# Graph attention layer: the adjacency leaves the logits and enters as a factor, and GpSimd makes the guard's operand

## The chip, the core and the metric

The kernel runs on one core of a Trainium2 chip. The metric is the device time of one execution in microseconds (us). Three executions of the kernel before were timed: 784.53, 782.66 and 786.05 us, median 784.53.

## What is computed

One transformer layer over 64 graphs of 128 nodes, width 256, 8 heads of 32, all in float32 at the interface:

```
normed = layernorm(hidden)
q, k, v = normed @ Wq + bq, normed @ Wk + bk, normed @ Wv + bv        # 8 heads
logits  = q @ k.T / sqrt(32) + (2 * adj - 1)                          # adj: 64 x 128 x 128
weights = softmax(logits) * (0.25 + 0.75 * adj)
weights = weights / max(sum(weights), 1e-6)
hidden  = hidden + (weights @ v) @ Wo + bo
out     = hidden + gelu(layernorm(hidden) @ Wf1 + bf1) @ Wf2 + bf2
```

Because of the maximum with 1e-6, the kernel needs two sums over each row: the sum of the weighted exponentials, and 1e-6 times the plain softmax denominator ("the guard"). The larger of the two divides the result.

## The kernel before, in words

**Stages.** The 64 graphs are worked in 16 units of 4. The first half of the kernel (up to about 430 us) is attention, all 16 units; the second half is the feed-forward part, again 16 units. Each engine has one queue written out by hand, and the loops run over two units at a time, since buffers alternate by unit. Within a unit each engine steps over j = 0 to 3 (graph b = 4u + j), and into these steps are woven the "pieces" of later units (normalised input transposed, adjacency transposed, q, k, v), by the table AHEAD (line 226): at j = 0 the pieces 5 and 6 (k) of the next unit, at j = 1 the pieces 7 and 8 (v) of the next unit, at j = 2 the pieces 0 and 1 (transposes) of the unit after it, at j = 3 its pieces 2 (adjacency) and 3 and 4 (q).

**One graph b in the kernel before.** TensorE (`logits`, from line 685) writes the transposed logits of 8 heads to two banks: per bank one 512-column matmul that adds 2 x adjacency (line 694, moving operand `two_ident`, weights `adj_hi`), four matmuls of stacked q and k (line 699), and, when VectorE has the row maxima of rough logits (`maximum`, line 961), eight matmuls that subtract them (line 703). ScalarE takes the exponential twice: `exponent` (line 493) to `e32` in float32, and `guard` (line 498) to `e_guard` in bfloat16 with log(1e-6) as bias. VectorE multiplies `e32` by the unit's `weight` (`weighted`, line 971, 128x1024 float32, both inputs in SBUF). ScalarE rounds the product to `p_hi` (line 482), and the rest `p_lo` is subtracted by GpSimd for j = 0, 1, 3 (line 366) and by VectorE for j = 2 (line 979, both inputs in SBUF). Then TensorE mixes the values (`mix_values`, line 707) from `p_hi`, `p_lo` and `e_guard`. TensorE's order in step j is: logits(b), rough logits(b+1), mixed values(b-1), then projection or transposes, then the pieces. It starts logits(b) only when guard(b-1) is done (line 689), and mixed values(b-1) only when `guard_ready` and `p_lo_ready` have come (lines 709, 710).

**Once per unit.** The adjacency is copied to float16 (`adj_hi`, line 433), transposed, copied to `adjT` (line 429), split (line 440), and mapped to 0.25 + 0.75 adj (`mix`, line 441). GpSimd subtracts the split (`adj_rest`, line 358), ScalarE takes its exponential (line 446), and GpSimd multiplies it with `mix` to `weight` (line 353).

**The queue of GpSimd in a unit** (line 376): p_lo of j = 0; the four small operations of `inv_std` (lines 335 to 341); adj_rest; p_lo of j = 1; weight of the next unit; p_lo of j = 3; then the bias added to `hid` (line 346, 128x1024 float32).

**The queue of ScalarE in step j** (line 533): exponent; at j = 2 two normalised rows (line 416); guard; at j = 1 one normalised row, which waits for GpSimd's `inv_std` (`offset_ready`, line 412); at j = 3 the exponential of line 446 and piece 2; p_hi; at j = 1 and 3 the attended values rounded (line 486); the pieces; at j = 1 the last normalised row.

**The queue of VectorE in step j** (line 1046): weighted(b); denominator(b-1), maximum(b+1), reciprocal, attended(b-1); at j = 2 p_lo; residual or att_part; the pieces; at j = 3 the statistics of a later unit.

Of the kernel before, what the change touches and what calls it, by code (L numbers as in the profile page):

```python
# [41 lines left out]
def gnn_layer(nc, x, adj, Wq, bq, Wk, bk, Wv, bv, Wo, bo, g1, b1, g2, b2, Wf1, bf1, Wf2, bf2, out):  # L42
# [16 lines left out]
    EXP_SCALE = 1.0 / (WS * WS)  # L59
    assert N == P and T == 512 and UNITS % 2 == 0  # L60

    ctx = ExitStack()
    with ctx:
# [23 lines left out]
        two_ident = sb("two_ident", [P, P], F16)  # L87
        ones_col = sb("ones_col", [P, 2], BF16)
        log_guard = sb("log_guard", [P, 1])
# [12 lines left out]
        adj_hi = [sb(f"adj_hi{p}", [P, U, P], F16) for p in range(2)]  # L102

        adjT = sb("adjT", [P, U * P])
        adjT_hi = sb("adjT_hi", [P, U * P], F16)
        adj_rest = sb("adj_rest", [P, U * P])
        rest_exp = sb("rest_exp", [P, U * P])
        mix = sb("mix", [P, U * P])
        quarter = sb("quarter", [P, 1])
        weight = [sb(f"weight{p}", [P, U, P]) for p in range(2)]  # L110
# [67 lines left out]
        adj_hi_ready = sem("adj_hi_ready")  # L178
        adjT_ready = sem("adjT_ready")
        mix_ready = sem("mix_ready")  # L180
        rest_ready = sem("rest_ready")
        rest_exp_ready = sem("rest_exp_ready")
# [57 lines left out]
        def _(sp):  # L240
# [42 lines left out]
            sp.wait_ge(adj_hi_ready, 1)  # L283
# [6 lines left out]
            def unit(u, par, load=True, ahead=True):  # L290
                if ahead:
                    sp.wait_ge(adj_hi_ready, u + 2)
# [27 lines left out]
        def _(pool):  # L320
# [28 lines left out]
            def weight_of(u, par):  # L349
                pool.wait_ge(rest_exp_ready, u + 1)  # L350
                if not (isinstance(u, int) and u < 2):
                    pool.wait_ge(p_ready, u * U - U)
                pool.tensor_tensor(weight[par][:, :, :].rearrange("p b q -> p (b q)"), mix[:, :], rest_exp[:, :],  # L353
                                   ALU.mult).then_inc(weight_ready, 1)

            def adjacency_rest(u):
                pool.wait_ge(mix_ready, u + 1)
                pool.tensor_tensor(adj_rest[:, :], adjT[:, :], adjT_hi[:, :], ALU.subtract)\
                    .then_inc(rest_ready, 1)
# [12 lines left out]
            adjacency_rest(0)  # L372
# [3 lines left out]
            def unit(u, par, nxt=True, ahead=True):  # L376
                part_of_p(u, 0)
                if nxt:
                    inv_std(u + 2)
                    adjacency_rest(u + 1)  # L380
                part_of_p(u, 1)
                if nxt:
                    weight_of(u + 1, 1 - par)
                part_of_p(u, 3)
                if ahead:
                    add_bias(u + 2, u + 2, bo_row)
                elif nxt:
                    add_bias(0, UNITS, bf2_row)
# [16 lines left out]
        def _(act):  # L405
# [25 lines left out]
            def adjacency_hi(u, par):  # L431

                act.activation(adj_hi[par][:, :, :].rearrange("p b k -> p (b k)"),
                               adj_sb[:, :, :].rearrange("p b k -> p (b k)"), ACT.Copy).then_inc(adj_hi_ready, 1)

            def adjacency_parts(u):
                if not (isinstance(u, int) and u == 0):
                    act.wait_ge(weight_ready, u)
                act.wait_ge(adjT_ready, u + 1)
                act.activation(adjT_hi[:, :], adjT[:, :], ACT.Copy)  # L440
                act.activation(mix[:, :], adjT[:, :], ACT.Identity, bias=quarter[:, :], scale=0.75)\
                    .then_inc(mix_ready, 1)

            def adjacency_rest(u):
                act.wait_ge(rest_ready, u + 1)
                act.activation(rest_exp[:, :], adj_rest[:, :], ACT.Exp, scale=2.0).then_inc(rest_exp_ready, 1)  # L446
# [16 lines left out]
            def piece(u, par, k):  # L463
                if k < 2:
                    norm_hi(u, k, front_bank(par, k))
                elif k == 2:
                    adjacency(u, par)
                elif k < 7:
                    qk_part(u, par, k - 3)
                    if k == 5:  # L470
                        adjacency_hi(u, par)
                    if k == 6:
                        adjacency_parts(u)
                else:
                    val_part(u, par, k - 7)
# [50 lines left out]
            adjacency_rest(0)  # L526
# [6 lines left out]
            def unit(u, par, first=False, last=2):  # L533
                for j in range(U):
# [60 lines left out]
        def _(pe):  # L595
# [38 lines left out]
            def piece(u, par, k):  # L634
# [11 lines left out]
                elif k < 7:  # L646
# [3 lines left out]
                    elif m == 1:  # L650
                        pe.wait_ge(adjT_ready, u + 1)
# [33 lines left out]
            def logits(u, j, par):  # L685

                b = u * U + j
                if not (isinstance(b, int) and b == 0):
                    pe.wait_ge(guard_ready, b)
                if j == 0:  # L690
                    pe.wait_ge(adj_hi_ready, u + 1)
                tok = slice(j * P, (j + 1) * P)
                for c in range(DC):
                    pe.matmul(logit[:, c * HC * P:(c + 1) * HC * P].rearrange("p (r q) -> p r q", q=P),  # L694
                              adj_hi[par][:, j, :], two_ident[:, :].unsqueeze(1).to_broadcast([P, HC, P]),
                              start=True, stop=False)
                    for r in range(HC):
                        h = c * HC + r
                        pe.matmul(logit[:, h * P:(h + 1) * P], stack[0:3 * HD, par, 1, c, r, tok],  # L699
                                  stack[0:3 * HD, par, 0, c, r, tok], start=False, stop=False)  # L700
                pe.wait_ge(shift_ready, b + 1)
                for h in range(H):
                    mm = pe.matmul(logit[:, h * P:(h + 1) * P], shift[:, h:h + 1].to_broadcast([P, P]),  # L703
                                   ident_bf[:, :], start=False, stop=(h % HC == HC - 1))
# [156 lines left out]
        def _(dve):  # L861
            dve.memset(quarter[:, :], 0.25)
            dve.memset(log_guard[:, :], math.log(GUARD))
            dve.memset(ones_col[:, :], 1.0)
# [5 lines left out]
            dve.tensor_scalar(two_ident[:, :], ident[:, :], 2.0 / EXP_SCALE, None, ALU.mult)  # L870
# [299 lines left out]
```

## Time and profile before

| what | us |
|---|---|
| median of the three runs (lowest, highest) | 784.53 (782.66, 786.05) |
| span of the profiled execution, first to last instruction | 783.3 |
| TensorE busy | 746.4 |
| ScalarE busy | 570.9 |
| VectorE busy | 527.4 |
| GpSimd busy | 296.6 |

No device time is listed for the profiled execution apart from its span; what lies around the span is taken from the median, 1.2 us. A busy time is the union of an engine's instructions. Two instructions of an engine may overlap a little in the records, so in a chain of instructions on one engine the distance between starts is the better cost. The recorded time of an instruction includes time in which it had been issued but was held up.

### The profile page before, as it was taken

The numbers are of one execution on the slowest core, as the hardware profiler recorded it, in microseconds if no ns is written. First come the engines' busy times: TensorE is split into PE (matmuls) and PEld (weight loads), VectorE is DVE, ScalarE is ACT, GpSimd is POOL, SyncE is SP. The second block draws the span as 40 slices with busy tenths as digits, with TensorE's granted clock in tenths as the row PEclk, the third lists the DMA queues.
The fourth block names the chain that finished last, engine by engine and source line by source line (L and its number), as shares of the span: only waits on it lengthen the run. The fifth ranks groups of instructions, "written<-read, shape, count | busy, mean of one in ns | idle before, by whom it ended". The sixth has DMA issues, their size and how long they took to land.

```text
span 783.3 us, 20786 instructions
## 1 busy us (share of the span) xinstructions
PE 746.4 (95%) x7732; PEld 554.9 (71%) x7732; DVE 527.4 (67%) x1008; ACT 570.9 (73%) x860; POOL 296.6 (38%) x250
## 2 busy tenths in 40 slices
PE   5789999999999999999988999999999999999998
PEld 4557778777787777877776666667777666666775
DVE  4679998899988999889987544444444444444432
ACT  4678898888988889888896666555556666655553
POOL 1435445755557545575464221221222222121120
PEclk9799999999999999999999999999999999999999
DMA  8442343333333333433220000000000000000000
GB/s 238 106 107 76 104 108 96 99 87 94 107 99 98 85 96 105 103 95 86 65 72 2 1 28 27 27 27 27 27 26 15 19 21 27 27 27 27 27 28 28
DMA packets 61853, 50.12 MB, mean 64 GB/s; under 512 B 9984, under 2 KB 61568, under 8 KB 61824
## 3 DMA queue, kind: packets, MB, share of 16 engines
q1 hardware_dynamic: 60736, 48.67, 22.8%
q10 hardware_dynamic: 1088, 1.05, 0.4%
q8 instruction: 20, 0.33, 0.2%
q14 instruction: 9, 0.07, 0.0%
HBM read 16.13 MB, written 8.39 MB: 31 GB/s over the span
## 4 chain that ended last, share of the span: by engine, by line
PE 90%; DVE 3%; ACT 3%; issue 2%; DMA 1%; SPq 0%; DVEq 0%; ACTq 0%
PE front L624 16%; PE mixed L819 11%; PE back L819 11%; PE logit L624 11%; PE rough L624 10%; PE back L624 5%; PE mixed L624 5%; PE logit L703 4%; PE front L631 3%; PE rough L681 3%; PE logit L699 3%; PE logit L694 3%; PE back L734 2%; PE mixed L723 1%; PE front L644 1%
## 5 line engine op out<-in xcount | busy, mean ns | idle before, releaser
L1101 DVE TENSOR_TENSOR stack<-stack 128x512 f16<-128x512 f32 x128 | 88.2, 690 | 74.4 <-ACT stack L575 74.4
L366 POOL TENSOR_TENSOR scratch<-scratch 128x1024 f16<-128x1024 f32 x48 | 102.2, 2130 | 61.8 <-ACT scratch L482 61.1
L572 ACT ACTIVATE stack<-rough,bias_folded 128x512 f32<-128x512 f32 x64 | 43.7, 683 | 91.2 <-PE rough L624 91.2
L971 DVE TENSOR_TENSOR scratch<-scratch,weight 128x1024 f32<-128x1024 f32 x64 | 83.0, 1297 | 33.7 <-ACT scratch L493 29.8
L819 PE MATMUL mixed<-wf_hi,stack 128*128 128x256 f16 x512 | 87.2, 273 | 0.0
L819 PE MATMUL back<-wf_hi,stack 128*128 128x256 f16 x512 | 86.5, 273 | 0.0
L335 POOL TENSOR_TENSOR minus_mean<-mv,minus_one 128x4 f32<-128x4 f32 x32 | 6.3, 197 | 210.1 <-DVE mv L884 210.1
L482 ACT ACTIVATE scratch<-scratch 128x1024 f16<-128x1024 f32 x64 | 67.6, 1056 | 24.7 <-DVE scratch L971 24.7
L931 DVE TENSOR_TENSOR nT_lo<-front,nT_hi 128x512 f16<-128x512 f32 x64 | 41.1, 683 | 65.5 <-ACT nT_hi L423 65.5
L575 ACT ACTIVATE stack<-stack 128x512 f16<-128x512 f32 x128 | 80.6, 630 | 4.1
L493 ACT ACTIVATE scratch<-logit 128x1024 f32<-128x1024 f32 x64 | 65.5, 1024 | 21.9 <-PE logit L703 21.7
L961 DVE TENSOR_REDUCE shift<-rough 128x8 bf16<-128x1024 f32 x64 | 77.5, 1211 | 0.1
L353 POOL TENSOR_TENSOR weight<-mix,rest_exp 128x512 f32<-128x512 f32 x16 | 27.9, 1741 | 117.3 <-ACT rest_exp L446 117.3
L498 ACT ACTIVATE scratch<-logit,log_guard 128x1024 bf16<-128x1024 f32 x64 | 71.3, 1113 | 0.0
L819 PE MATMUL mixed<-wf_lo,stack 128*128 128x256 f16 x256 | 69.8, 273 | 0.0
L819 PE MATMUL back<-wf_lo,stack 128*128 128x256 f16 x256 | 69.8, 273 | 0.0
L416 ACT ACTIVATE nrm<-hid,offset,rstd 128x256 f32 (+1 forms) x128 | 69.3, 590 | 0.0
L423 ACT ACTIVATE nT_hi<-front 128x512 f16<-128x512 f32 x64 | 34.8, 595 | 38.9 <-PE front L631 38.8
L346 POOL TENSOR_TENSOR hid<-hid,bf_row 128x1024 f32 (+1 forms) x16 | 38.6, 2412 | 61.7 <-ACT nrm L416 61.7
L624 PE MATMUL mixed<-v_hi,scratch 128*128 128x33 f16 x1024 | 48.5, 178 | 14.0 <-issue 14.0
L624 PEld LDWEIGHTS mixed<-v_hi,scratch 128*128 128x128 f16 x1024 | 44.5, 96 | 18.5 <-issue 17.0
L819 PEld LDWEIGHTS mixed<-wf_hi,stack 128*128 128x128 f16 x512 | 50.0, 98 | 9.8 <-DVE stack L1101 2.5
(135 smaller groups left out, 2101.0 us busy)
## 6 DMA issues: line engine op xcount, KB each, us to landing
stack<-qT SPq DMA_DIRECT2D x192, 64.0 KB, 2.0
stack<-kT SPq DMA_DIRECT2D x192, 64.0 KB, 2.1
hid<-in_x SPq DMA_DIRECT2D x16, 512.0 KB, 3.5
out<-hid SPq DMA_DIRECT2D x32, 256.0 KB, 2.2
adj_sb<-in_adj SPq DMA_DIRECT2D x16, 256.0 KB, 3.1
scratch<-in_L_gnn_Wf SPq DMA_DIRECT2D x2, 1024.0 KB, 8.4
scratch<-in_L_gnn_Wq ACTq DMA_DIRECT2D x1, 256.0 KB, 4.1
scratch<-in_L_gnn_Wk ACTq DMA_DIRECT2D x1, 256.0 KB, 6.1
```

The source lines that it names most:

```text
L366: pool.tensor_tensor(p_lo[j % 2], p32[j % 2], p_hi[j % 2], ALU.subtract).then_inc(p_lo_ready, 1)
L416: ins = act.activation(nrm[:, j, :], hid[:, bass.ds(u * U + j, 1), :].rearrange("p a n -> p (a n)"), ACT.Identity, bias=offset[:, j:j + 1] ...
L482: act.activation(p_hi[s], p32[s], ACT.Copy).then_inc(p_hi_ready, 1)
L493: act.activation(e32[s], logit[:, :], ACT.Exp, scale=EXP_SCALE).then_inc(exp_ready, 1)
L498: act.activation(e_guard[s], logit[:, :], ACT.Exp, bias=log_guard[:, :], scale=EXP_SCALE)\
L572: act.activation(h32[:, f % 4, :], hbank[f % 4], ACT.Gelu, bias=bias_folded[:, 4 + f:5 + f], scale=1.0 / WS).then_inc(gelu_done, 1)
L575: act.activation(h_hi[:, f, :], h32[:, f % 4, :], ACT.Copy).then_inc(h_hi_ready, 1)
L624: mm = pe.matmul(dst, lhs, rhs, start=(n == 0), stop=(n == len(pairs) - 1))
L819: mm = pe.matmul(obank[m][:, jj * D:(jj + 1) * D], lhs, rhs, start=(f == 0 and n == 0), stop=(f == FC - 1 and n == 2))
L961: dve.tensor_reduce(shift[:, :], rough[:, :].rearrange("p (h k) -> p h k", k=P), AX.X, ALU.max, negate=True).then_inc(shift_ready, 1)
L971: dve.tensor_tensor(p32[j % 2].rearrange("p (h q) -> p h q", q=P), e32[j % 2].rearrange("p (h q) -> p h q", q=P), graph(weight[par], j), A ...
L1101: dve.tensor_tensor(h_lo[:, f, :], h32[:, f % 4, :], h_hi[:, f, :], ALU.subtract)\
```

## The change

The factor exp(2 adj) is taken out of the logits and multiplied into the weights, which now hold (0.25 + 0.75 adj) x exp(2 adj). ScalarE makes exp(2 adj) once per unit (`boost`, 128x512 float32). Line 694's matmuls, `adj_hi`, `adjT`, the split and `adj_rest` go. The guard's operand is no longer a second exponential on ScalarE: GpSimd multiplies `e32` with `boost` for each graph (128x1024, float32 inputs in SBUF, bfloat16 out). TensorE's logits(b) now wait for `exp_ready` of b-1 instead of `guard_ready`. SyncE's load of the next adjacency waits for the transpose (`adj_T`) instead of `adj_hi`. `exponent` waits also for GpSimd's guard of two graphs before.

```diff
@@ gpsimd @@
-                pool.wait_ge(rest_exp_ready, u + 1)
+                pool.wait_ge(boost_ready, u + 1)
...
-            def adjacency_rest(u):
-                pool.wait_ge(mix_ready, u + 1)
-                pool.tensor_tensor(adj_rest[:, :], adjT[:, :], adjT_hi[:, :], ALU.subtract)\
-                    .then_inc(rest_ready, 1)
+            def guard(u, j, par):
+                b = u * U + j
+                pool.wait_ge(exp_ready, b + 1)
+                if not (isinstance(b, int) and b < 2):
+                    pool.wait_ge(mixed_done, b - 1)
+                pool.tensor_tensor(e_guard[j % 2].rearrange("p (h q) -> p h q", q=P),
+                                   e32[j % 2].rearrange("p (h q) -> p h q", q=P),
+                                   graph(boost[par], j), ALU.mult).then_inc(guard_ready, 1)
...
             def unit(u, par, nxt=True, ahead=True):
+                guard(u, 0, par)
                 part_of_p(u, 0)
                 if nxt:
                     inv_std(u + 2)
-                    adjacency_rest(u + 1)
+                guard(u, 1, par)
                 part_of_p(u, 1)
+                guard(u, 2, par)
                 if nxt:
                     weight_of(u + 1, 1 - par)
+                guard(u, 3, par)
                 part_of_p(u, 3)
@@ scalar @@
             def adjacency(u, par):
                 act.wait_ge(adj_T, u + 1)
-                if not (isinstance(u, int) and u == 0):
-                    act.wait_ge(rest_ready, u)
-                act.activation(adjT[:, :], front_bank(par, 2)[:, :], ACT.Copy).then_inc(adjT_ready, 1)
...
+                if not (isinstance(u, int) and u < 2):
+                    act.wait_ge(weight_ready, u - 1)
+                act.activation(mix[par][:, :], front_bank(par, 2)[:, :], ACT.Identity, bias=quarter[:, :],
+                               scale=0.75 * KEEP).then_inc(mix_ready, 1)
+
+            def adjacency_boost(u, par):
+
+                act.wait_ge(mix_ready, u + 1)
+                if not (isinstance(u, int) and u < 2):
+                    act.wait_ge(guard_ready, u * U - U)
+                act.activation(boost[par][:, :, :].rearrange("p b q -> p (b q)"), mix[par][:, :], ACT.Exp,
+                               bias=unmix[:, :], scale=2.0 / (0.75 * KEEP)).then_inc(boost_ready, 1)
...
                     act.wait_ge(p_ready, b - 1)
+                    act.wait_ge(guard_ready, b - 1)
                 act.activation(e32[s], logit[:, :], ACT.Exp, scale=EXP_SCALE).then_inc(exp_ready, 1)
-
-            def guard(b, s):
-                if not (isinstance(b, int) and b < 2):
-                    act.wait_ge(mixed_done, b - 1)
-                act.activation(e_guard[s], logit[:, :], ACT.Exp, bias=log_guard[:, :], scale=EXP_SCALE)\
-                    .then_inc(guard_ready, 1)
...
-                    guard(b, j % 2)
                     if j == 1 and last > 0:
                         normalise(u + 2 if last > 1 else 0, u + 2, (0,))
-                    if j == 3 and last > 0:
-                        adjacency_rest(u + 1)
+                    if j == 2 and last > 0:
+                        adjacency_boost(u + 1, 1 - par)
@@ tensor @@
-                    pe.wait_ge(guard_ready, b)
-                if j == 0:
-                    pe.wait_ge(adj_hi_ready, u + 1)
+                    pe.wait_ge(exp_ready, b)
                 tok = slice(j * P, (j + 1) * P)
                 for c in range(DC):
-                    pe.matmul(logit[:, c * HC * P:(c + 1) * HC * P].rearrange("p (r q) -> p r q", q=P),
-                              adj_hi[par][:, j, :], two_ident[:, :].unsqueeze(1).to_broadcast([P, HC, P]),
-                              start=True, stop=False)
                     for r in range(HC):
                         h = c * HC + r
                         pe.matmul(logit[:, h * P:(h + 1) * P], stack[0:3 * HD, par, 1, c, r, tok],
-                                  stack[0:3 * HD, par, 0, c, r, tok], start=False, stop=False)
+                                  stack[0:3 * HD, par, 0, c, r, tok], start=(r == 0), stop=False,
+                                  skip_group_check=True)
```

The guard's factor 1e-6 is now split between a constant 2^-20 in `ones_col` and a scale of `mix` and `quarter`; these are constants and cost nothing.

## Rows read from the trace of the kernel before

**Rows 1.** The page, part 1: busy us, share of the span, instructions.

```profile
PE 746.4 (95%) x7732; PEld 554.9 (71%) x7732; DVE 527.4 (67%) x1008; ACT 570.9 (73%) x860; POOL 296.6 (38%) x250
```

**Rows 2.** Busy times of one unit's stretch, 24.42 us, with granted clock and DMA.

```profile
core 0: us, PE busy (x) PEld busy (x) DVE busy (x) ACT busy (x) POOL busy (x), PEclk, DMA share, GB/s
200.00:224.42 24.42, 23.77 (x331) 19.06 (x329) 22.17 (x42) 21.94 (x32) 14.15 (x12) 1.00 0.36 97
```

**Rows 3.** The page, part 4: the chain that ended last, by engine.

```profile
PE 90%; DVE 3%; ACT 3%; issue 2%; DMA 1%; SPq 0%; DVEq 0%; ACTq 0%
```

**Rows 4.** Groups by shape, whole span: busy us, mean ns, idle time before them.

```profile
L694 PE MATMUL logit<-two_ident,adj_hi 128*128 128x512 f16 x128 | 48.7, 381 | 0.0
L498 ACT ACTIVATE scratch<-logit,log_guard 128x1024 bf16<-128x1024 f32 x64 | 71.3, 1113 | 0.0
L440 ACT ACTIVATE adjT_hi<-adjT 128x512 f16<-128x512 f32 x16 | 10.0, 624 | 0.0
```

**Rows 5.** Timeline of TensorE: start, us, instruction; from j = 2 of one unit on.

```profile
203.00 0.38 PE L694 MATMUL logit<-two_ident,adj_hi 128*128 128x512 f16 x1
203.22 0.39 PE L699 MATMUL logit<-stack 96*128 96x128 f16 x4
...
209.92 0.18 PE L624 MATMUL mixed<-v_hi,scratch 128*128 128x33 f16 x1 [0.65 <-issue]
```

**Rows 6.** Timeline of GpSimd, j = 3 of one unit to j = 1 of the next.

```profile
213.91 2.13 POOL L366 TENSOR_TENSOR scratch<-scratch 128x1024 f16<-128x1024 f32 x1
215.99 2.36 POOL L346 TENSOR_TENSOR hid<-hid,bo_row 128x1024 f32 x1
220.61 2.13 POOL L366 TENSOR_TENSOR scratch<-scratch 128x1024 f16<-128x1024 f32 x1 [2.25 <-ACT scratch L482]
222.70 0.20 POOL L335 TENSOR_TENSOR minus_mean<-mv,minus_one 128x4 f32<-128x4 f32 x1
...
224.38 2.14 POOL L358 TENSOR_TENSOR adj_rest<-adjT,adjT_hi 128x512 f32<-128x512 f32 x1
226.76 2.13 POOL L366 TENSOR_TENSOR scratch<-scratch 128x1024 f16<-128x1024 f32 x1 [0.24 <-ACT scratch L482]
```

**Rows 7.** Timeline of VectorE: its two-input operations around the same unit.

```profile
208.59 1.23 DVE L979 TENSOR_TENSOR scratch<-scratch 128x1024 f16<-128x1024 f32 x1
...
211.53 1.21 DVE L971 TENSOR_TENSOR scratch<-scratch,weight 128x1024 f32<-128x1024 f32 x1
...
218.06 1.38 DVE L971 TENSOR_TENSOR scratch<-scratch,weight 128x1024 f32<-128x1024 f32 x1 [0.31 <-DVE bn L878]
...
224.28 1.23 DVE L971 TENSOR_TENSOR scratch<-scratch,weight 128x1024 f32<-128x1024 f32 x1 [0.88 <-ACT scratch L493]
```

**Rows 8.** Timelines of GpSimd and VectorE at 52.6 us.

```profile
52.61 1.15 POOL L358 TENSOR_TENSOR adj_rest<-adjT,adjT_hi 128x512 f32<-128x512 f32 x1
...
52.72 2.12 DVE L971 TENSOR_TENSOR scratch<-scratch,weight 128x1024 f32<-128x1024 f32 x1 [1.29 <-ACT scratch L493]
```

**Rows 9.** Timelines of GpSimd and VectorE at 409 to 414 us.

```profile
408.98 2.13 POOL L366 TENSOR_TENSOR scratch<-scratch 128x1024 f16<-128x1024 f32 x1
411.06 3.33 POOL L346 TENSOR_TENSOR hid<-hid,bf_row 128x1024 f32<-128x1024 f32 x1
...
410.74 1.45 DVE L971 TENSOR_TENSOR scratch<-scratch,weight 128x1024 f32<-128x1024 f32 x1 [0.61 <-ACT scratch L493]
```

**Rows 10.** Timeline of ScalarE, j = 1 to the exponent of j = 2.

```profile
224.13 1.12 ACT L498 ACTIVATE scratch<-logit,log_guard 128x1024 bf16<-128x1024 f32 x1
225.13 0.61 ACT L416 ACTIVATE nrm<-hid,offset,rstd 128x256 f32 x1
225.62 1.06 ACT L482 ACTIVATE scratch<-scratch 128x1024 f16<-128x1024 f32 x1
...
228.11 0.59 ACT L416 ACTIVATE nrm<-hid,offset,rstd 128x256 f32 x1
228.95 1.02 ACT L493 ACTIVATE scratch<-logit 128x1024 f32<-128x1024 f32 x1 [0.25 <-PE logit L703]
```

More of the change, by code:

```diff
@@ L59, in gnn_layer @@
     EXP_SCALE = 1.0 / (WS * WS)
+    GUARD_UNIT = 2.0 ** -20
+    KEEP = GUARD_UNIT / GUARD
     assert N == P and T == 512 and UNITS % 2 == 0
@@ L101, in gnn_layer @@
         adj_sb = sb("adj_sb", [P, U, P])
[L102 to L108, printed above, removed]
+        mix = [sb(f"mix{p}", [P, U * P]) for p in range(2)]
+        boost = [sb(f"boost{p}", [P, U, P]) for p in range(2)]
         quarter = sb("quarter", [P, 1])
+        unmix = sb("unmix", [P, 1])
         weight = [sb(f"weight{p}", [P, U, P]) for p in range(2)]
@@ L177, in gnn_layer @@
         adj_T = sem("adj_T")
-        adj_hi_ready = sem("adj_hi_ready")
-        adjT_ready = sem("adjT_ready")
         mix_ready = sem("mix_ready")
-        rest_ready = sem("rest_ready")
-        rest_exp_ready = sem("rest_exp_ready")
+        boost_ready = sem("boost_ready")
         weight_ready = sem("weight_ready")
@@ L282, in _ @@
             stack_up(0, 0, 0)
-            sp.wait_ge(adj_hi_ready, 1)
+            sp.wait_ge(adj_T, 1)
             load_adj(1)
@@ L291, in unit @@
                 if ahead:
-                    sp.wait_ge(adj_hi_ready, u + 2)
+                    sp.wait_ge(adj_T, u + 2)
                     load_adj(u + 2)
@@ L349, in weight_of @@
             def weight_of(u, par):
-                pool.wait_ge(rest_exp_ready, u + 1)
+                pool.wait_ge(boost_ready, u + 1)
                 if not (isinstance(u, int) and u < 2):
                     pool.wait_ge(p_ready, u * U - U)
-                pool.tensor_tensor(weight[par][:, :, :].rearrange("p b q -> p (b q)"), mix[:, :], rest_exp[:, :],
-                                   ALU.mult).then_inc(weight_ready, 1)
-            def adjacency_rest(u):
-                pool.wait_ge(mix_ready, u + 1)
-                pool.tensor_tensor(adj_rest[:, :], adjT[:, :], adjT_hi[:, :], ALU.subtract)\
-                    .then_inc(rest_ready, 1)
+                pool.tensor_tensor(weight[par][:, :, :].rearrange("p b q -> p (b q)"), mix[par][:, :],
+                                   boost[par][:, :, :].rearrange("p b q -> p (b q)"), ALU.mult)\
+                    .then_inc(weight_ready, 1)
+            def guard(u, j, par):
[6 more added lines that the diff above has]
+                                   graph(boost[par], j), ALU.mult).then_inc(guard_ready, 1)
             def part_of_p(u, j):
@@ L371, in _ @@
             add_bias(0, 0, bo_row)
-            adjacency_rest(0)
             weight_of(0, 0)
@@ L426, in adjacency @@
                 act.wait_ge(adj_T, u + 1)
-                if not (isinstance(u, int) and u == 0):
-                    act.wait_ge(rest_ready, u)
-                act.activation(adjT[:, :], front_bank(par, 2)[:, :], ACT.Copy).then_inc(adjT_ready, 1)
[L431 to L446, printed above, removed]
+                if not (isinstance(u, int) and u < 2):
[8 more added lines that the diff above has]
+                               bias=unmix[:, :], scale=2.0 / (0.75 * KEEP)).then_inc(boost_ready, 1)
             def qk_part(u, par, m):
@@ L469, in piece @@
                     qk_part(u, par, k - 3)
[L470 to L473, printed above, removed]
                 else:
@@ L525, in _ @@
             normalise(1, 1, range(U))
-            adjacency_rest(0)
+            adjacency_boost(0, 0)
             for k in range(3):
@@ L650, in piece @@
                     elif m == 1:
-                        pe.wait_ge(adjT_ready, u + 1)
+                        pe.wait_ge(mix_ready, u + 1)
                     else:
@@ L703, in logits @@
                     mm = pe.matmul(logit[:, h * P:(h + 1) * P], shift[:, h:h + 1].to_broadcast([P, P]),
-                                   ident_bf[:, :], start=False, stop=(h % HC == HC - 1))
+                                   ident_bf[:, :], start=False, stop=(h % HC == HC - 1), skip_group_check=True)
                 mm.then_inc(logit_done, 1)
@@ L861, in _ @@
         def _(dve):
-            dve.memset(quarter[:, :], 0.25)
-            dve.memset(log_guard[:, :], math.log(GUARD))
-            dve.memset(ones_col[:, :], 1.0)
+            dve.memset(quarter[:, :], 0.25 * KEEP)
+            dve.memset(unmix[:, :], -2.0 / 3.0)
+            dve.memset(ones_col[:, :], GUARD_UNIT)
             for p in range(2):
@@ L869, in _ @@
             dve.tensor_copy(ident_bf[:, :], ident[:, :])
-            dve.tensor_scalar(two_ident[:, :], ident[:, :], 2.0 / EXP_SCALE, None, ALU.mult)
             dve.wait_ge(consts_set, 1)
```

2 lines of the change are left out of this document (removed).

## The prediction

> **What bounds the kernel now.** I read the page's busy shares first [rows 1]: TensorE is at 95% of the span, GpSimd at 38%. That invites the reading that TensorE bounds everything and GpSimd has room. A mean over both halves of the kernel says little, though, and the change touches only attention. So the second view is the busy time of one attention unit, 24.42 us [rows 2]: TensorE 23.77, VectorE 22.17, ScalarE 21.94, GpSimd 14.15, at the full granted clock (1.00, the 2.4 GHz level). The reader is to see two things. TensorE leads, but VectorE is only 1.6 us behind, so a gain on TensorE is worth at most about 2 us a unit before VectorE is the bound. And GpSimd, called idle by the page, works 14.15 of 24.42 us. The chain that ended last is 90% TensorE [rows 3]. The third view, TensorE's timeline, shows its one clear gap in the unit: 0.65 us at j = 3 before the mixed values [rows 5], which start 0.10 after VectorE's p_lo ends at 209.82 [rows 7].
>
> The fourth view decides my forecast: GpSimd's and VectorE's timelines side by side. At 52.61 GpSimd starts a 128x512 operation that takes 1.15; VectorE's weighted product starts at 52.72 and takes 2.12 instead of 1.22, ending 1.08 after GpSimd's end [rows 7, 8]. In steady state the order is reversed: the product starts at 224.28 and ends at 225.51, and the same GpSimd operation, started at 224.38, takes 2.14 and ends at 226.52, 1.01 after it [rows 6, 7]. So an operation of VectorE with both inputs in SBUF and an operation of GpSimd don't run together: the one that starts second stands until the first is done, and then saves 0.14 us of its own start-up. At 410.74 the product stands behind p_lo (end 411.11), and it then goes ahead of GpSimd's next operation: it ends at 412.19 = 411.11 + 1.08, and the bias addition, 2.36 alone, takes 3.33 [rows 6, 9]. The product at 218.06 ends at 219.44, 1.09 after the bias addition's end at 218.35 [rows 6, 7]: same thing.
>
> **The change part by part.**
>
> *Removed from TensorE.* 8 matmuls of line 694 a unit, 128 in all. Their distance to the next start is 0.22 us [rows 5], so 1.75 us a unit, 28 us in all (the 381 ns mean [rows 4] overlaps its neighbours). If nothing else stood in the way this would be the whole promise of the change: 24.42 down to 22.7 us a unit.
>
> *Removed from ScalarE.* 64 guard exponentials of 1.113 us, 71 us, and of the five adjacency operations of a unit (one is the 0.62 us of line 440) three go [rows 4]. ScalarE falls from 21.94 to about 16 us a unit. It isn't the bound, so I cost this at nothing by itself; what it hid comes below.
>
> *Moved waits.* Logits(b) wait for the exponential instead of the guard, 1.1 us earlier; now that wait mostly doesn't bind, so 0. SyncE's adjacency load starts earlier, nothing waits for it: 0. The buffers of mix and boost are doubled, and their waits look back a unit: 0.
>
> *Added to GpSimd.* 4 guards a unit, less adj_rest. The trace has no such operation. Nearest is p_lo, 128x1024, two float32 inputs, a two-byte output: 2.13 us, 2.08 from start to next start [rows 6]. The dearer bound is the bias addition with its repeated input and float32 output, 2.36 [rows 6]. Nothing of this width on GpSimd is cheaper than 2.13. I take 2.13, since inputs and output size match, and keep 2.36 for the range. The Trainium skill (GPSIMD Engine Reference, Elementwise — side-by-side cycle accounting) puts a two-input operation at about 2.6 cycles per element at 1.2 GHz, 2.22 us here as an estimate. By that figure the four guards would cost 0.4 us a unit more than by the row, some 6 us in all; I keep the row.
>
> GpSimd then issues 4 x 2.08 + 3 x 2.08 + 2.31 (bias) + 1.15 (weight) + 1.68 (inv_std, 222.70 to 224.38 [rows 6]) = 19.70 us a unit. VectorE's four products and its one p_lo hold both off for 5 x 1.08 = 5.40. Together 25.10, or 24.4 if each of five blocked starts saves its 0.14. **That is already the present period**, with GpSimd never idle. The 1.75 us of TensorE can't be gained, unless the two engines stop excluding each other.
>
> *What is late next.* The guard and the weighted product of a graph are released by the same exponential, so they meet every time. With both engines idle VectorE starts first (about 0.03 us after the exponential) and the guard stands 1.2 us; with VectorE late, the guard takes 2.1 us ahead of the product, and p_hi, p_lo and the mixed values shift with it. I followed the waits around one unit. The longest loop, starting where GpSimd's p_lo of j = 0 ends, is:
>
> - product of j = 1 behind it 1.08; inv_std 1.68 (2.76)
> - ScalarE at j = 1: the first normalised row waits for inv_std. Before, the guard exponential filled that time (224.13, then the row at 225.13 [rows 10]). From this row to the end of the last one (228.70) 3.58, and 0.03 to start, holding p_hi, two roundings and v (6.37); exponent of j = 2, 1.02 (7.39)
> - product of j = 2, VectorE first, 1.25 (8.64); guard of j = 2 behind it 1.99 (10.63)
> - VectorE's p_lo behind that 1.08; weight behind that 1.01 (12.72); guard of j = 3, 2.08 (14.80); product behind it 1.08 (15.88)
> - p_hi 1.09, p_lo of j = 3, 2.15 (19.12), bias addition 2.31 (21.43), product of j = 0 behind it 1.09, guard of j = 0 behind that 1.99, p_lo 2.08: **26.6 us**
>
> TensorE's work of 22.0 us lies beside this loop and stands in it several times (for p_lo of j = 3 and of j = 0 above all). 26.6 - 24.42 = 2.2 us a unit. From the first product of unit 0 (46.5 us) to that of unit 15 (410.74 [rows 9]) are 15 periods: +33 us. The last unit lacks weight, inv_std and bias, and the feed-forward half doesn't change: 0, up to +2. The prologue loses some ScalarE work: -1, at most -2.5. **Sum: +32 against the span of 783.3, so 815.5 plus the 1.2 around it: 817 us**, the same offset that the median of 784.5 has.
>
> With guards of 2.36 the loop has 4 x 0.23 more, 27.5 us: +46, 830. At the packed floor (24.4 to 25.1) it is +0 to +10, 784 to 795.
>
> The Trainium skill (SBUF — State Buffer, Who interferes with whom) says that the engine which issues first takes the shared port pair for the whole instruction and the other fully blocks, that a VectorE operation with two SBUF inputs is such a case, and that a reduction isn't. The rows agree on the exclusion, but a blocked start is 0.14 cheaper than blocking in full. By the page's rule the seven places of my loop where one stands behind the other would each cost 0.14 more, 1.0 us a unit, and the sum would be 832.
>
> **The rivals.**
>
> *A, the promise holds (faster).* If the exclusion costs little, because the guards fall into gaps, TensorE stays the bound: 24.42 - 1.75 = 22.7 a unit, -26 us, 758. For it: GpSimd idles 10 us of a unit, and p_lo has slack of a few tenths on TensorE's side. Against it: rows 8 and 9, and the sum of 25.1. VectorE's 22.0 leaves hardly any room either. Chance 0.09.
>
> *B, packing is nearly perfect (no change, or a little slower).* The guards delay only themselves, and no engine waits for inv_std: 24.4 to 25.1 a unit, 784 to 795. For it: the guard's result is needed only a step later. Against it: one queue, so that every guard stands ahead of a p_lo that TensorE waits for within 0.3 us. Chance 0.15, a third of it within 0.5%.
>
> *C, my loop (slower), 817*, up to 830 with guards of 2.36. For it: each of its steps has a row. Against it: the order of two engines that come within 0.1 us of each other can't be read from the rows of before. Chance 0.60.
>
> *D, worse than the loop.* VectorE loses the race for the shared access at more places, or guards with the repeated input take over 2.4 us: two more turns of 1 us a unit, 28.6 and more, 840 and above. The point from which it decides is a guard of 2.5 us or a GpSimd idle share under 5%. Chance 0.16.
>
> The change also has to do what it says: that GpSimd writes the guard is plain in the diff, so no chance for that.
>
> **How the numbers follow.** A measurement of this kernel tells about 0.5% (4 us) from no change. Faster: A, 0.09 (plus nothing of B). Within 0.5%: a third of B, 0.05. Slower: the rest of B, C and D, 0.86. The range leaves out A and most of D: 788 to 840 holds most of B's slower part, all of C, and the start of D, about 0.8. The forecast is C's.
>
> **What the profile after would show.** Right: guards of 2.1 to 2.4 us when alone and over 3 us when behind a product; some products of 2 to 3.3 us; GpSimd busy 21 to 26 us of a unit of 26 to 27; TensorE at 83 to 86% with gaps before the mixed values, released by GpSimd's p_lo or guard; the wait of ScalarE's row at j = 1 for GpSimd. Wrong: products all at 1.2 us while guards run beside them (no exclusion, then A), or a period at 25 us with GpSimd never idle (B). If the period is 26 to 27 but ScalarE never waits for inv_std, the sum is right and my loop isn't.

## The result, and the profile after

The changed kernel takes 833.84 us (median of 4; 829.41 to 834.81) against 785.29 of the kernel before beside it: a ratio of 1.060, 95% interval 1.056 to 1.064, or 48.6 us slower. The profiled execution took 834.12 us, with a span of 832.3. The forecast was 817, the range 788 to 840. A kernel's executions mostly agree within 1%, but one of the kernel before took 870.70 us and three of the four in experiment 8 some 20 us more than its fastest, all at a lower granted clock; ratios leave such executions out.

The page, part 1 and the chain's first line, which answer to [rows 1, 3]:

```profile
PE 745.8 (90%) x7604; PEld 553.9 (67%) x7604; DVE 565.1 (68%) x1007; ACT 487.4 (59%) x748; POOL 463.6 (56%) x298
...
PE 49%; DVE 15%; issue 13%; POOL 13%; ACT 7%; SPq 1%; DMA 1%; POOLq 0%; ACTq 0%; DVEq 0%
```

TensorE has 128 matmuls less, but its busy time is the same: part of the work now ran at the lower clock. Its share of the last chain fell from 90% to 49%. The difference is made in attention. Here are two units, cut from one product of j = 0 to the next; the columns are those of [rows 2], which they answer:

```profile
128.24:155.68 27.44, 22.52 (x323) 18.27 (x321) 24.62 (x42) 16.68 (x24) 24.68 (x14) 1.00 0.32 86
...
240.31:267.31 27.00, 23.80 (x322) 18.92 (x321) 24.36 (x41) 16.79 (x24) 23.97 (x14) 0.94 0.32 87
```

A unit takes 27.4 instead of 24.4 us (27.0 where the granted clock falls, and 28.7 and 28.4 in the two units where that begins). GpSimd and VectorE are both at 24.6 of it, and ScalarE has fallen to 16.7. From the first product of unit 0 to that of unit 15 it is 45.38 to 455.69, 410.3 us against 364.3 before: +46.0, a mean of 27.35 a unit. The last unit, from its first product to its last, adds 2.4 (17.93 against 15.52), and what follows it 1.7; the start is 1.1 earlier. Together 49.0, the difference of the spans.

One turn of the loop, from GpSimd's timeline and then VectorE's and ScalarE's (start, us, instruction):

```profile
388.76 3.41 POOL L355 TENSOR_TENSOR scratch<-scratch,boost 128x1024 bf16<-128x1024 f32 x1 [0.29 <-ACT scratch L482]
392.12 2.27 POOL L346 TENSOR_TENSOR weight<-mix,boost 128x512 f32<-128x512 f32 x1
394.35 2.36 POOL L355 TENSOR_TENSOR scratch<-scratch,boost 128x1024 bf16<-128x1024 f32 x1
399.02 2.13 POOL L364 TENSOR_TENSOR scratch<-scratch 128x1024 f16<-128x1024 f32 x1 [2.31 <-ACT scratch L470]
401.10 2.35 POOL L339 TENSOR_TENSOR hid<-hid,bo_row 128x1024 f32 x1
403.42 3.35 POOL L355 TENSOR_TENSOR scratch<-scratch,boost 128x1024 bf16<-128x1024 f32 x1
406.73 2.12 POOL L364 TENSOR_TENSOR scratch<-scratch 128x1024 f16<-128x1024 f32 x1
408.81 1.18 POOL L328 TENSOR_TENSOR minus_mean<-mv,minus_one 128x4 f32<-128x4 f32 x1
```

```profile
388.72 1.23 DVE L948 TENSOR_TENSOR scratch<-scratch,weight 128x1024 f32<-128x1024 f32 x1 [0.49 <-ACT scratch L482]
...
391.64 1.61 DVE L956 TENSOR_TENSOR scratch<-scratch 128x1024 f16<-128x1024 f32 x1
...
394.97 2.82 DVE L948 TENSOR_TENSOR scratch<-scratch,weight 128x1024 f32<-128x1024 f32 x1
...
402.88 1.66 DVE L948 TENSOR_TENSOR scratch<-scratch,weight 128x1024 f32<-128x1024 f32 x1
...
408.42 1.51 DVE L948 TENSOR_TENSOR scratch<-scratch,weight 128x1024 f32<-128x1024 f32 x1
```

```profile
411.55 0.60 ACT L416 ACTIVATE nrm<-hid,offset,rstd 128x256 f32<-128x256 f32 x1 [3.49 <-POOL offset L334]
...
414.93 1.03 ACT L482 ACTIVATE scratch<-logit 128x1024 f32<-128x1024 f32 x1
```

Add starts and durations, and every handover is there. The product of j = 2 starts 0.04 ahead of the guard and ends at 389.95; the guard ends at 392.17, 2.22 later (2.36 less 0.14). VectorE's p_lo, waiting since 391.64, ends 1.08 behind that; the weight ends 1.14 behind p_lo (1.27 alone, less 0.13). The guard of j = 3 ends at 396.71 and the product behind it at 397.79, 2.82 us after its start. Only then can p_hi and p_lo of j = 3 follow. At 402.88, 403.42 and 408.42 the same pattern goes on, to ScalarE's row, which waits 3.49 us for inv_std.

### The profile page after: what moved, and what is told of

It is laid out like the page before. It is cut to its first block, busy times and chain, and to the rows that moved or that the text cites. A ratio compares the mean times of both kernels' runs of the same rounds, so it can differ in the third digit from the quotient of the medians.

```text
span 832.3 us, 20533 instructions
## 1 busy us (share of the span) xinstructions
PE 745.8 (90%) x7604; PEld 553.9 (67%) x7604; DVE 565.1 (68%) x1007; ACT 487.4 (59%) x748; POOL 463.6 (56%) x298
## 4 chain that ended last, share of the span: by engine, by line
PE 49%; DVE 15%; issue 13%; POOL 13%; ACT 7%; SPq 1%; DMA 1%; POOLq 0%; ACTq 0%; DVEq 0%
PE mixed L797 10%; PE back L797 10%; PE logit L606 10%; PE rough L606 10%; DVE scratch L948 7%; POOL scratch L355 4%; POOL scratch L364 4%; PE front L606 4%; ACT scratch L470 3%; DVE shift L938 3%; ACT scratch L482 2%; PE front L613 2%; DVE nT_lo L908 1%; POOL rstd L332 1%; DVE hid L986 1%
## 5 line engine op out<-in xcount | busy, mean ns | idle before, releaser
L355 POOL TENSOR_TENSOR scratch<-scratch,boost 128x1024 bf16<-128x1024 f32 x64 | 183.2, 2862 | 17.3 <-ACT scratch L482 17.0
L328 POOL TENSOR_TENSOR minus_mean<-mv,minus_one 128x4 f32<-128x4 f32 x32 | 16.2, 507 | 211.5 <-DVE mv L861 211.5
L948 DVE TENSOR_TENSOR scratch<-scratch,weight 128x1024 f32<-128x1024 f32 x64 | 116.3, 1817 | 18.1 <-ACT scratch L482 13.9
L482 ACT ACTIVATE scratch<-logit 128x1024 f32<-128x1024 f32 x64 | 65.5, 1024 | 13.1 <-PE logit L681 11.9
L797 PEld LDWEIGHTS back<-wf_hi,stack 128*128 128x128 f16 x512 | 50.1, 98 | 5.6
```

Source lines behind the costliest of these rows:

```text
L355: pool.tensor_tensor(e_guard[j % 2].rearrange("p (h q) -> p h q", q=P), e32[j % 2].rearrange("p (h q) -> p h q", q=P), graph(boost[par], j ...
L797: mm = pe.matmul(obank[m][:, jj * D:(jj + 1) * D], lhs, rhs, start=(f == 0 and n == 0), stop=(f == FC - 1 and n == 2))
L948: dve.tensor_tensor(p32[j % 2].rearrange("p (h q) -> p h q", q=P), e32[j % 2].rearrange("p (h q) -> p h q", q=P), graph(weight[par], j), A ...
```

## Experiments

Units are cut as above; their lengths are from the run's profile, the times and ratios (with their 95% intervals) are against the kernel before on the same chip.

**1. The guard off GpSimd.** ScalarE makes it from the logits, GpSimd has none.

```diff
+            def guard(b, s):
+                if not (isinstance(b, int) and b < 2):
+                    act.wait_ge(mixed_done, b - 1)
+                act.activation(e_guard[s], logit[:, :], ACT.Exp, scale=EXP_SCALE).then_inc(guard_ready, 1)
...
-                    pe.wait_ge(exp_ready, b)
+                    pe.wait_ge(guard_ready, b)
```

> The changed kernel with the guard's operand made by ScalarE again, as exp of the logits without the adjacency's factor (so the guard leaves out exp(2 adj)); GpSimd makes no guard. Exclusion theory (GpSimd's and VectorE's two-input operations exclude each other and the added guards close a loop of 27.4 us): without the guards on GpSimd the unit falls to 22.7 to 23.3 us, TensorE's 22.0 of work plus small waits, 757 to 768 us, at granted clock 1.00. Rival, that taking the adjacency out of the logits itself hurts (order of waits, clock of TensorE): stays above 785.

Measured: 795.71 us, 1.014 (1.011 to 1.016). The guards on GpSimd are thus worth 38 us, but what is left of the change is still 10 us slower than the kernel before, which my theory didn't allow and its rival did (above 785). Its units alternate. The windows of one of each kind:

```profile
194.42:220.82 26.40, 23.90 (x324) 19.46 (x323) 22.80 (x41) 20.44 (x28) 11.98 (x10) 0.94 0.33 90
220.82:245.46 24.64, 22.00 (x320) 18.08 (x319) 22.37 (x42) 20.42 (x28) 11.34 (x9) 1.00 0.36 96
```

and inside the long one, TensorE's wait at j = 3, and what its clock then does (windows):

```profile
211.11 0.18 PE L598 MATMUL mixed<-v_hi,scratch 128*128 128x33 f16 x1 [1.91 <-DVE scratch L948]
```

```profile
209.00:211.10 2.10, 0.20 (x4) 0.04 (x2) 1.60 (x3) 2.10 (x4) 0.92 (x1) 1.00 0.40 105
211.10:215.00 3.90, 3.89 (x51) 3.26 (x52) 3.55 (x6) 2.63 (x4) 0.00 (x0) 0.66 0.30 108
215.00:218.00 3.00, 3.00 (x20) 1.54 (x19) 2.47 (x5) 1.59 (x4) 2.78 (x2) 0.87 0.00 0
```

TensorE stands for 1.91 us for VectorE's p_lo, and behind the wait the clock is at the 1.2 GHz level for part of the next 7 us. The unit is 1.76 us longer, with the same work on TensorE. The wait alone doesn't decide it, though: the short units have it too, at 1.93 us, and keep the clock. The waits of the eight units from 150 to 350 us, in total, times and longest:

```profile
PE mixed L598 <- DVE scratch L948: 15.4, 8, 1.9
```

Much of this wait comes with the change. In the kernel before it is 0.65, and 0.95 without line 694's matmuls (experiment 5). Here ScalarE's `boost` stands at j = 2 between the guard and p_hi and holds p_hi up by 0.61, and GpSimd's `weight`, now released at j = 2, makes VectorE's p_lo take 1.46 instead of 1.23:

```profile
207.78 0.72 ACT L424 ACTIVATE boost<-mix,unmix 128x512 f32<-128x512 f32 x1
208.66 1.27 POOL L346 TENSOR_TENSOR weight<-mix,boost 128x512 f32<-128x512 f32 x1 [3.71 <-ACT boost L424]
209.54 1.46 DVE L948 TENSOR_TENSOR scratch<-scratch 128x1024 f16<-128x1024 f32 x1 [0.50 <-ACT scratch L457]
```

That is a reading of this trace; no run moves `boost`.

**2. Half a guard.** GpSimd multiplies 512 of 1024 columns.

> The changed kernel, where GpSimd makes the guard's operand for 4 of 8 heads only (512 of 1024 columns; the other heads' guard is left at zero). Exclusion theory: the guard takes about 1.2 instead of 2.35 us and the loop holds four, so the loop falls by 4.5 to about 22.9 us, and TensorE and VectorE (22.0 each) with their waits take over: 23 to 24.4 us a unit, 765 to 785 us. Rival, that the number of handovers and not their length counts: 27.4 falls by less than 2 us a unit, 805 to 825.

Measured: 796.66 us, 1.014 (1.011 to 1.016). The length of the guard counts, not the number of handovers: the loop is gone, and units of 24.4 to 24.9 at clock 1.00 stand beside units of 26.1 at 0.93, much as in experiment 1. The rival of handovers falls; the time is 12 us over my bound. That bound left out the clock; the four units at 0.93 and one at 0.94, each about 1.5 us longer, make up 7 to 8 of the 12.

**3. ScalarE's row moved behind the wait.**

> The changed kernel with ScalarE's first normalised row of j = 1, which waits 3.5 us for GpSimd's inv_std, moved behind p_hi, the attended values and v, to the other row. Loop theory as predicted (the loop passes through this wait): the wait goes, but the next loop, through guard and p_lo of j = 1 on GpSimd to the product of j = 2, is only some 0.2 us a unit shorter: -3 us, 828 to 834. If the wait is alone in setting the period: -15 us or more, under 818. If the loop doesn't pass there at all: no change within 2 us.

Measured: 836.63 us, 1.065 (1.063 to 1.067); units 27.5. That is 2.6 us above my range. So the wait of 3.5 us that my loop passes through isn't what alone sets the period. What takes its place isn't the loop through guard and p_lo of j = 1 that I had expected: that p_lo ends at 307.08, and the product of j = 2 waits for its exponential, which ends at 307.37:

```profile
307.41 1.23 DVE L946 TENSOR_TENSOR scratch<-scratch,weight 128x1024 f32<-128x1024 f32 x1 [1.20 <-ACT scratch L482]
```

ScalarE is late there because its two roundings of v now wait 0.69 and 0.93 us for TensorE, and both rows stand behind them. The path through guard and p_lo is 0.3 us shorter. The run is 2.8 us longer than the changed kernel: its first product comes 1.8 earlier, and the 15 periods take 4.7 more, with two units of 29.2 among them, where the clock begins to fall.

**4. The product always first.** GpSimd's guard waits for `p_ready` instead of `exp_ready`.

> The changed kernel with GpSimd's guard waiting for VectorE's product (p_ready) instead of the exponential, so the product always goes first. Exclusion theory: the product of j = 3 takes 1.2 instead of 2.8 us, p_hi comes 1.6 earlier, and guard and p_lo of j = 3 end 0.5 us earlier, as GpSimd's queue holds both: 7 us less, 823 to 829. Plain-load theory (GpSimd is only full, and who goes first is of no account): 830 to 836. If VectorE is the bound: 810 or less, since its blocked time goes.

Measured: 837.31 us, 1.066 (1.063 to 1.068). A miss. Products of j = 3 do take 1.21, but GpSimd then stands idle for 1.2 to 1.9 us before a guard, its queue shifts, and in most units the product of j = 0 meets the bias addition instead:

```profile
232.42 1.21 DVE L948 TENSOR_TENSOR scratch<-scratch,weight 128x1024 f32<-128x1024 f32 x1
...
238.96 2.59 DVE L948 TENSOR_TENSOR scratch<-scratch,weight 128x1024 f32<-128x1024 f32 x1 [0.31 <-DVE bn L855]
```

Units of 26.1 (three of them, where both pass) stand beside 27.5, and 28.7 to 30.1 where the clock falls. The order within a pair moves the collision, it doesn't remove it.

**5. Only TensorE's part of the change.** The kernel before without line 694.

```diff
-                    pe.matmul(logit[:, c * HC * P:(c + 1) * HC * P].rearrange("p (r q) -> p r q", q=P),
-                              adj_hi[par][:, j, :], two_ident[:, :].unsqueeze(1).to_broadcast([P, HC, P]),
-                              start=True, stop=False)
```

> The kernel before with nothing but line 694's 128 matmuls taken out (the logits and the guard lose 2 adj; all adjacency work on the other engines stays). Forecast's price for them: 1.75 us a unit, TensorE-bound, 757 to 760 us. Chain theory (TensorE waits at j = 3 for the p_lo of j = 2, so what it saves behind the exponent of j = 2 is lost in that wait): 1.3 us a unit, 23.1, about 765. Clock theory (the wait grows from 0.65 to over 1 us and the granted clock then falls for a stretch, as in the run with the guard on ScalarE, where units alternate 24.65 and 26.40 us): some units 1.75 us longer, 770 to 785.

Measured: 782.53 us, 0.996 (0.994 to 0.998): 3.9 us gained out of the 28 that the matmuls take. The time lies in the range that I gave for the clock, but the clock isn't the cause: units are 24.0 to 24.1 at 1.00, and the times by the forecast's price and by the chain are both far too low. The waits for issue and for GpSimd's p_lo ahead of the mixed values:

```profile
233.14 0.18 PE L624 MATMUL mixed<-v_hi,scratch 128*128 128x33 f16 x1 [0.95 <-issue]
...
246.32 0.18 PE L624 MATMUL mixed<-v_hi,scratch 128*128 128x33 f16 x1 [0.59 <-POOL scratch L366]
```

```profile
217.22:241.26 24.04, 22.33 (x322) 18.25 (x320) 22.19 (x42) 21.84 (x31) 14.10 (x11) 1.00 0.36 98
```

TensorE now waits 0.95 at j = 3 (0.65 in [rows 5]) and 0.59 at j = 1 for p_lo. Its busy time in a unit fell by 1.4 us (23.77 to 22.33), the unit by 0.38. **The kernel before wasn't bounded by TensorE's work**, though it was 97% busy in attention: p_lo came nearly as late as TensorE did, and the 0.25 us for which ScalarE waited for TensorE in [rows 10] are gone: its timeline here has no gap from k of j = 0 to the adjacency of j = 3, 16 us of a unit of 24.04.

**6. The clock alone.** Experiment 1 with 8 matmuls of 512 columns in TensorE's wait.

```diff
+                    if j == 3:
+                        for _ in range(8):
+                            pe.matmul(rough[:, 0:512], w_qkvo["q"][0][:, 0, 0:P],
+                                      w_qkvo["q"][0][:, :, :].rearrange("p c n -> p (c n)"), start=True, stop=True)
```

> The run with the guard on ScalarE, plus 8 matmuls of 512 columns (1.73 us) into a bank that is free then, at j = 3 in the 1.91 us in which TensorE waits for VectorE's p_lo; their result is overwritten. Clock theory: TensorE stays busy, clock 1.00 in every unit, all units 24.65 us: 795.7 less 7 x 1.75 = 783 to 785. If the clock has nothing to do with the waiting, or more work on TensorE only adds: 795 or more.

Measured: 789.7 us, 1.005 (1.003 to 1.006). More work on TensorE makes the kernel 6.0 us faster than experiment 1, or 7 by the two ratios, as the runs were on different chips. Every unit but the first and the last two is at clock 1.00, and none alternates:

```profile
193.57:218.40 24.83, 23.97 (x330) 19.00 (x329) 22.54 (x41) 20.43 (x28) 11.69 (x10) 1.00 0.36 95
218.40:243.18 24.78, 23.89 (x330) 18.92 (x328) 22.52 (x41) 20.43 (x28) 11.63 (x10) 1.00 0.35 95
```

It is 5 to 7 us short of what I expected: units that were 24.64 are now 24.8, and attention begins 1.9 later.

**7. The same in the changed kernel**, with 4 matmuls.

> The changed kernel with 4 such matmuls (0.87 us) in the wait of j = 3 (1.0 us). Exclusion theory: the loop through GpSimd and VectorE sets 27.0 to 27.5 a unit at either clock, so the time stays at 830 to 836. If the fall of TensorE's clock (mean 0.94 in half of the units) is what costs: under 825.

Measured: 833.72 us, 1.058 (1.055 to 1.062), as long as the changed kernel. Four matmuls didn't keep the clock up (eight of the units between the first and the last two are at 0.91 to 0.95), so this run doesn't switch the clock off. But it repeats what the two units of the changed kernel show: 27.3 to 27.6 at clock 0.99 and 1.00, 27.0 to 27.1 at 0.94 and 0.95. Where GpSimd and VectorE set the period, the clock costs nothing once it has settled into falling in every unit; the units in which that begins are longer (28.7 and 28.5). The trace of the changed kernel shows why the units at 0.94 are even a little shorter. At the lower clock k comes late from TensorE, so the product of j = 1 starts behind p_lo and no longer stands ahead of inv_std. inv_std's first operation then takes 0.19 instead of 1.18, and ScalarE's row waits 1.53 us instead of 3.49:

```profile
273.47 1.02 POOL L332 TENSOR_TENSOR rstd<-var_eps,minus_half 128x4 f32<-128x4 f32 x1
```

```profile
273.90 1.23 DVE L948 TENSOR_TENSOR scratch<-scratch,weight 128x1024 f32<-128x1024 f32 x1 [0.48 <-ACT scratch L482]
```

**8. The multiplication on VectorE.**

> The changed kernel with the same multiplication by boost on VectorE instead of GpSimd, behind the maximum. VectorE's own work becomes 22.0 + 4 x 1.13 = 26.5 us a unit, and it is the bound: 26.5 to 27.2, 815 to 828 us, a little under the 834 of GpSimd. If only GpSimd's slowness were the trouble (2.35 against 1.15 us a guard, no other engine near its limit): under 800.

Measured: 879.84, 899.98, 901.63 and 902.32 us; the profile is of 901.63. A clear miss: even the lowest is 52 us over my figure. Alone the multiplication takes 1.21, but it is one more two-input operation of VectorE, and it meets GpSimd's p_lo:

```profile
271.39 2.13 POOL L355 TENSOR_TENSOR scratch<-scratch 128x1024 f16<-128x1024 f32 x1 [4.29 <-ACT scratch L457]
```

```profile
271.62 2.98 DVE L943 TENSOR_TENSOR scratch<-scratch,boost 128x1024 bf16<-128x1024 f32 x1
```

The multiplication ends 1.08 behind p_lo. In this profile VectorE is busy for 30.6 of 32.0 to 32.8 us a unit, and the clock is at 0.84 to 0.89; how the fastest execution divides isn't recorded. I had added the multiplications' own time and left out their collisions, the very thing I had counted on GpSimd.

**9. GpSimd as busy, but its guards read only 4 columns.**

```diff
-                pool.tensor_tensor(e_guard[j % 2].rearrange("p (h q) -> p h q", q=P),
...
+                pool.tensor_tensor(tiny[:, :], minus_one[:, :], minus_one[:, :], ALU.mult)
+                pool.memset(e_guard[j % 2], 0.0)
+                pool.memset(dump[:, :], 0.0).then_inc(guard_ready, 1)
```

> The changed kernel, where each guard on GpSimd is replaced by two memsets and a 4-column multiplication (about 2 us together by the 0.2 us of a 128-column memset): GpSimd is as full as before, but in that time reads nothing from SBUF (the guard is left at zero). Exclusion theory: VectorE's products run beside the memsets at 1.22 us (in the changed kernel 1.5 to 2.8), and the unit falls to about 25 us or less, 785 to 800. Plain-load theory (GpSimd's queue is only long): the unit stays within 0.35 x 4 us of 27.4, 815 to 830.

Measured: 813.13 us, 1.035 (1.033 to 1.038): 21 us under the changed kernel, and between my two ranges, 13 us over the one of exclusion and 2 under the one of plain load. The time bears out neither in full; the products bear out the exclusion. Here the product of j = 3 stands beside the memsets:

```profile
272.58 0.20 POOL L359 TENSOR_TENSOR tiny<-minus_one 128x4 f32<-128x4 f32 x1
272.71 0.95 POOL L360 MEMSET scratch<- 128x1024 bf16 x1
273.60 1.38 POOL L361 MEMSET dump<- 128x1536 f32 x1
```

```profile
273.20 1.22 DVE L952 TENSOR_TENSOR scratch<-scratch,weight 128x1024 f32<-128x1024 f32 x1
```

```profile
254.22:279.74 25.52, 22.40 (x323) 18.32 (x321) 22.60 (x41) 16.88 (x24) 24.47 (x22) 1.00 0.35 93
```

It starts at 273.20 inside a memset, takes its 1.22 and ends inside the next; in the changed kernel it takes 2.82. GpSimd is as busy as there (24.47), in a unit of 25.5. So of the 3.0 us that a unit lost, 1.9 goes with the guards' reading from SBUF. The rest stays with a queue that is as full, and whose p_lo, bias and weight still read; this run doesn't tell these two apart. That the run isn't near 800 is the clock again: nine of its units are at 0.94 and 26.5 to 26.9 long. The Trainium skill (SBUF — State Buffer, Who interferes with whom) says that a VectorE instruction with two SBUF inputs contends with a GpSimd instruction that reads SBUF, not with one that only writes it; this row agrees.

**10. The cost without the saving.**

> The kernel before with the four multiplications a unit added on GpSimd (same shape, into a buffer of their own that nobody reads; exponent waits for them as in the changed kernel); TensorE's adjacency matmuls and ScalarE's guard stay. If the added multiplications are the whole loss: 27.4 us a unit and adj_rest's 1.15 on top, 27.4 to 28.6, 830 to 850, as slow as the changed kernel or a little slower. If the loss came from taking work away from TensorE (its clock): well under 825.

Measured: 873.18 us, 1.112 (1.110 to 1.115). The rival under 825 falls: the multiplications alone do the harm. It is 23 us over my range, though: units are 28.7 to 28.9 or 30.4 to 30.6, all but one of them with the clock at 0.89 to 0.94. It is also 39 us over the changed kernel: what that one takes from ScalarE, TensorE and GpSimd (adj_rest) counts for more once the loop is stretched. I didn't separate the three.

**11. A link of the loop taken out.** The bias addition over 4 columns.

> The changed kernel with GpSimd's bias addition (2.36 us a unit) made over 4 of 256 columns only (bo and bf2 are added in 4 columns, left out in the others). Loop theory: p_lo of j = 3, bias, product and guard of j = 0 follow each other in the loop, so the unit falls by 2.1 to 25.2 us, unless another loop ends within that: 800 to 812. If the loop doesn't pass there: within 3 us of 834.

Measured: 820.83 us, 1.046 (1.043 to 1.049): the loop does pass there, but the unit falls by 0.9 to 26.5, not by 2.1, and the time is 9 us over my range; another loop is as close as that. GpSimd is then busy for 20.8 of 26.5 us and VectorE for 24.7. The trace shows where the other loop passes, through VectorE's own queue. From the end of the product of j = 3 (307.18) it works without a gap, through q and the statistics, and 0.28 behind them starts the product of j = 0, which now finds a guard ahead of it:

```profile
310.79 1.39 DVE L855 BATCH_NORM_STATS2 bn<-hid 128x6 f32 x4
312.46 1.96 DVE L948 TENSOR_TENSOR scratch<-scratch,weight 128x1024 f32<-128x1024 f32 x1 [0.28 <-DVE bn L855]
```

GpSimd's p_lo of j = 0 then waits for p_hi, 2.25 us at 289.03.

## Why the prediction was right, and where it wasn't

The direction, the range and the mechanism held: operations exclude each other, the two engines' meetings stretch the queue, and TensorE's saving is gone.

- **The guard's duration was mis-sized.** I took 2.13 from p_lo and kept 2.36 as the dear bound. It takes 2.35 alone, as the bias addition does. The prediction counts the dearer guard four times (27.5 a unit, 830), but its loop as listed passes through three guards, of j = 2, 3 and 0: 27.3 and 827. So that 830 came nearer to 833.84 owes something to the miscount. The period is 13 of the 17 us missed, and three guards of 0.23 over 15 periods are 10 of them.
- **The weight was mis-sized too.** The prediction has 1.15, which is what adj_rest takes, a subtraction of the same size; the weight is a multiplication and takes 1.27 alone. In the loop that is 1.14 instead of 1.01, 2 us in all.
- **Each handover had the size that I read from before**: 1.08 for VectorE behind GpSimd, the 0.14 saved at a blocked start (2.36 alone, 2.22 behind the product). By the rule of full blocking that the prediction takes from the Trainium skill (SBUF — State Buffer, Who interferes with whom) these would have been 0.14 longer, and the trace didn't show that. The sum of 832 by that rule is nearer to the measured time than mine, but by luck: the missing time lay in the guards.
- **The loop itself was one of several of nearly equal length.** Experiment 3 removed one of its links without any gain, experiment 11 removed another for less than half its price. The sum came out near because the others are about as long, which I hadn't seen; that part is luck.
- **The last unit and what follows it** cost 4.1 us where I had 0 to 2; the start gave back the 1 us that I had.
- **Rival A was priced wrongly**, and with it the sentence that TensorE's 1.75 us are lost only as long as the engines exclude each other. Without the guards on GpSimd the time is 795.7, and 789.7 with the clock kept up, not 758. The matmuls alone are worth 3.9 us (experiment 5). I had seen the 0.65 us wait at j = 3 and that VectorE was close, but took TensorE's 97% for the bound.
- **The clock was missing from my step on TensorE.** All was costed at the 2.4 GHz level. In the changed kernel it falls in about half of the units and hardly costs: 2.3 us where it begins, and the later units are shorter by about as much. In experiments 1, 2 and 9 the units concerned are 1.2 to 1.8 us longer.

Among the runs only experiment 5 is below the kernel before, by 0.4%, and it leaves out the adjacency's term; none that computes the reference is.

What stays open: why in experiment 1 only every second unit falls to the lower clock, with the same wait in each; what another place for `boost` would give; and how the 39 us divide by which experiment 10 is slower than the changed kernel.

## What to carry to other kernels

Before moving an elementwise operation to an engine that looks idle, count how long the shared access would be held: GpSimd's operations that read SBUF plus VectorE's with two SBUF inputs. If that sum is near the period, as here (25.1 of 24.42 us), nothing is gained, whichever of the two does the work. And a busy share of 97% isn't yet a bound: see whether the engine's small waits have a partner that would be late too, and what its clock does when those waits grow.

## What the runs showed of the hardware

- A multiplication or addition of 128x1024 on GpSimd with a repeated input takes 2.35 us, a subtraction without one 2.13; on VectorE multiplication and subtraction take 1.21 to 1.23. The repeated input isn't what costs: at 128x512 the multiplication with one takes 1.26 (experiment 2), the one without, `weight`, 1.27, and the subtraction of adj_rest 1.15. Only subtractions were cheaper here; why isn't shown.
- An operation of VectorE that stands behind one of GpSimd gets in before GpSimd's next, even if that follows at once: at 408.42 the product waits for p_lo and then holds up the first operation of inv_std, which takes 1.18 instead of 0.20.
- Not every operation of GpSimd holds VectorE for its whole length: the power of 128x4 at 273.47 runs for 1.02 us, and the product that starts inside it takes 1.23.
- Waits of 1.26 us (the changed kernel) and 1.91 us (experiment 1) stood just ahead of a fall of TensorE's clock to 1.2 GHz for some microseconds; in other units of the same kernels waits as long left it at 2.4. The waits of 0.65 and 0.95 us in the steady units of the kernel before and of experiment 5 left it at 2.4 in every one. Filling the wait of experiment 1 with matmuls of no use, so that 0.18 us of it remained, kept the clock at 2.4 GHz and made the kernel 6.0 us faster. The Trainium skill (TensorE: Matmul & The Clock Gate, HAM oscillation — how this bites in real kernels) describes a fall behind waits for DMA that returns with every step of a loop. In experiment 1 it returns behind waits for VectorE, and in every second unit only.
